# Storing one-hot matrices in the first attention phase of a graph network and loading them in two later phases

**Profiler page.** How to read it: one execution, slowest core, us unless ns; L and a number is a source line. 1 busy time by engine, 2 the same in 40 slices (tenths; PEclk the granted TensorE clock), 3 DMA queues, 4 the chain that set the end, 5 groups by cost and what they waited for, 6 DMA issues and landing times. The chain is left out here.

```text
span 8635.0 us, 165030 instructions
## 1 busy us (share of the span) xinstructions
PE 6635.2 (77%) x31396; PEld 4652.1 (54%) x31397; DVE 5864.4 (68%) x17070; ACT 4302.4 (50%) x13957; POOL 5352.8 (62%) x5301
## 2 busy tenths in 40 slices
PE   0547877778786568888888886069999999999989
PEld 0334444444443445555555554057777777777778
DVE  4357777778786577777777777856666666666633
ACT  0335555555554257778877776523333333333322
POOL 1057777777776177777777776156666666666621
PEclk9767676766667878889888898589999999999999
DMA  3335555555554345555555555644444444444433
GB/s 60 93 105 152 151 154 152 149 151 157 152 152 131 117 134 152 155 153 155 156 154 153 155 156 157 193 123 123 120 123 123 121 122 123 122 121 123 123 109 110
DMA packets 783659, 1173.34 MB, mean 136 GB/s; under 512 B 455521, under 2 KB 545042, under 8 KB 781924
## 3 DMA queue, kind: packets, MB, share of 16 engines
q0 software_dynamic: 266736, 753.44, 31.2%
q1 hardware_dynamic: 516804, 419.48, 16.6%
q10 hardware_dynamic: 80, 0.02, 0.0%
HBM read 1032.44 MB, written 192.74 MB: 142 GB/s over the span
## 5 line engine op out<-in xcount | busy, mean ns | idle before, releaser
L1022 POOL DMA_INDIRECT attend_G<-table,attend_index x3392 | 3411.5, 1006 | 1186.9 <-issue 874.6
L1071 PE MATMUL attend_psP<-attend_G,attend_hot 128*128 128x260 f32 x6656 | 2614.0, 513 | 347.7 <-DVE all_acc L1278 116.9
L1164 ACT ACTIVATE attend_G<-attend_G 128x64 f32<-128x64 f32 x9984 | 2427.2, 336 | 6.8
L1565 POOL DMA_INDIRECT messages_G<-h,messages_index x1696 | 1786.8, 1054 | 853.6 <-PE messages_psP L1619 434.3
L1071 PEld LDWEIGHTS attend_psP<-attend_G,attend_hot 128*128 128x128 f32 x6656 | 1383.3, 239 | 968.7 <-DVE all_acc L1278 416.7
L1278 DVE TENSOR_TENSOR all_acc<-all_acc,attend_psP 128x260 f32 x3120 | 1308.5, 419 | 181.0 <-PE attend_psP L1071 69.2
L1611 PE MATMUL messages_psG<-messages_W,messages_hidden 128*128 128x256 f32 x4992 | 1252.3, 380 | 0.0
L1611 PEld LDWEIGHTS messages_psG<-messages_W,messages_hidden 128*128 128x128 f32 x4992 | 855.4, 191 | 163.8 <-issue 0.3
L1656 ACT ACTIVATE messages_gate<-messages_psG 128x512 f32<-128x512 f32 x624 | 372.6, 597 | 1057.3 <-PE messages_psG L1611 1055.1
L1619 PE MATMUL messages_psP<-messages_G,messages_hot 128*128 128x256 f32 x3328 | 866.2, 383 | 0.0
L1721 DVE TENSOR_TENSOR all_acc<-all_acc,messages_psP 128x256 f32 x1664 | 695.9, 418 | 247.5 <-DVE messages_G L1703 85.7
(11 more groups left out here) (244 smaller groups left out, 7875.1 us busy)
## 6 DMA issues: line engine op xcount, KB each, us to landing
attend_local_b<-local_row SPq DMA_DIRECT2D x212, 512.0 KB
attend_G<-table,attend_index POOLq DMA_INDIRECT x3392
gates<-attend_gate SPq DMA_DIRECT2D x106, 512.0 KB
messages_early<-gates SPq DMA_DIRECT2D x106, 512.0 KB
attr<-in_edge_attr_dram SPq DMA_DIRECT2D x104, 480.0 KB
messages_rbf<-attr SPq DMA_DIRECT2D x1272, 32.0 KB
messages_G<-h,messages_index POOLq DMA_INDIRECT x1696
table<-project_row POOLq DMA_DIRECT2D x48, 520.0 KB, 3.4
```

The source lines that it names most:

```text
L1022: pool.indirect_dma_start(G[:, p, u, :], None, M.table, bass.IndirectOffsetOnAxis(index[:, p, u:u + 1], 0))\
L1071: pe.matmul(psP[:, u % BANKS, 0:ROW], hot[:, p, u, :], G[:, p, u, :], start=True, stop=True).then_inc(summed, 1)
L1164: ins = act.activation(row, row, ACT.Copy, scale=G[:, p, u, h * HW + D:h * HW + HW])
L1565: pool.indirect_dma_start(G[:, p, u, :], None, M.h3, bass.IndirectOffsetOnAxis(index[:, p, u:u + 1], 0))\
```

**Old kernel.**

| what | value |
|---|---|
| median of 3 runs | 8646.88 us (8644.71 to 8648.25) |
| the profiled execution | 8637.02 us, span 8635.0 us |
| mean granted TensorE clock | 0.851 of full speed |
| busy: TensorE, weight loads | 6635.2 us (77%), 4652.1 us (54%) |
| busy: VectorE, ScalarE, GpSimd | 5864.4 us (68%), 4302.4 us (50%), 5352.8 us (62%) |
| DMA | 1173.34 MB, mean 136 GB/s |
| gathers of the attention phases | 3392, 1006 ns each on GpSimd |

**Reference program.**

```python
x: [12500, 256]; src, dst: [200000]; edge_attr_64: [200000, 64]

def gat_conv(h, src, dst, W, al, ar, residual):        # twice
    feat = (h @ W).reshape(N, 4, 64)
    el = sum(feat * al, -1); er = sum(feat * ar, -1)
    e = leaky_relu(el[src] + er[dst], 0.2)
    ex = exp(e - segment_max(e, dst)[dst])
    a = ex / segment_sum(ex, dst)[dst]
    rst = segment_sum(feat[src] * a[:, :, None], dst)
    return elu(rst (+ h if residual))

gate = sigmoid(silu(edge_attr @ W1 + b1) @ W2 + b2)    # the messages
aggr = segment_sum(gate * h[src], dst)
upd = silu(concat([h, aggr]) @ U1 + c1) @ U2 + c2
```

**Change tried.** The first attention phase writes each iteration's 16 one-hot matrices (128 rows of 8 KB, 1 MB) from SBUF to a new DRAM tensor. The second attention phase and the messages phase no longer build them: SyncE loads them from there, in the same two buffers, after the last sum that read the buffer. In the first phase the store is issued ahead of the tables of iteration i + 2; in the other two the load is issued after the tables. The end of the phases waits for the last transfers.

```diff
@@ -932,6 +932,7 @@
                  "bias_linked", "passed_gate"))
             rbf_up = [sem(f"rbf_up{p}") for p in range(2)]
             gate_stored = [sem(f"gate_stored{p}") for p in range(2)]
+        hot_moved = [sem(f"hot_moved{p}") for p in range(2)]
         CREDIT = BANKS
         OWN = U - U // 4
         PAIR = 2
@@ -963,6 +964,12 @@
                 for v in range(QUAD):
                     b = sp.snap(blocks[v], min_val=0, max_val=S.EB - 1)
                     sp.dma_start(rbf[:, p, v, :], M.attr[bass.ds(b * P, P), :]).then_inc(rbf_up[p], 16)
+
+            def hots(i, p):
+                row = M.hot[bass.ds(i * P, P), :]
+                both = hot[:, p, :, :].rearrange("p u e -> p (u e)")
+                out, own = (row, both) if layer == 1 else (both, row)
+                sp.dma_start(out, own).then_inc(hot_moved[p], 16)
 
             sp.dma_start(tile_r, M.tile.rearrange("(o n) -> o n", o=1)).then_inc(tiles_up, 16)
             sp.dma_start(block_r, M.block.rearrange("(o n) -> o n", o=1)).then_inc(tiles_up, 16)
@@ -981,13 +988,19 @@
                 sp.wait_ge(M.attr_up, S.attr_copies * 16)
                 attributes(0, 0)
                 attributes(1, 1)
+            if layer == 2:
+                sp.wait_ge(ready, 1)
+                hots(0, 0)
+                hots(1, 1)
             with sp.Fori(0, NI // 2) as j:
                 for p in range(2):
                     i = j * 2 + p
 
                     sp.wait_ge(gathered[p], j * (16 * U) + 16 * U)
                     sp.wait_ge(shrunk_up, i + 1)
-                    sp.wait_ge(hot_up, 4 * i + 4)
+                    if layer == 1:
+                        sp.wait_ge(hot_up, 4 * i + 4)
+                        hots(i, p)
                     tables(i + 2, p)
                     if gates is not None:
                         sp.wait_ge(gate_turned, i + 1)
@@ -995,6 +1008,9 @@
                         sp.wait_ge(gates_up, 2 * i + 4)
                         sp.dma_start(M.gates[bass.ds(i * P, P), :], gate[:, p, :, :].rearrange("p v f -> p (v f)"))\
                             .then_inc(gate_stored[p], 16)
+                    if layer == 2:
+                        sp.wait_ge(summed, i * U + U)
+                        hots(i + 2, p)
                     if attr is not None:
                         share = bass.ds(i * S.share, S.share)
                         sp.dma_start(M.attr[share, :].rearrange("(a b) f -> a (b f)", a=16),
@@ -1003,6 +1019,10 @@
                 sp.dma_start(M.attr[NI * S.share:S.E, :], attr[NI * S.share:S.E, :]).then_inc(M.attr_up, 16)
             sp.wait_ge(tiles_up, 32)
             for p in range(2):
+                if layer == 1:
+                    sp.wait_ge(hot_up, 4 * NI + 4)
+                    hots(NI + p, p)
+                sp.wait_ge(hot_moved[p], (NI // 2 + 1) * 16)
                 if gates is not None:
                     sp.dma_start(M.gates[(NI + p) * P:(NI + p + 1) * P, :], gate[:, p, :, :].rearrange("p v f -> p (v f)"))\
                         .then_inc(gate_stored[p], 16)
@@ -1111,7 +1131,10 @@
                 for p in range(2):
                     i = j * 2 + p
                     steps = prepare(i + 1, 1 - p, j + p)
-                    pe.wait_ge(hot_up, 4 * i + 4)
+                    if layer == 1:
+                        pe.wait_ge(hot_up, 4 * i + 4)
+                    else:
+                        hold(pe, hot_moved[p], j * 16 + 16, passed_pe)
                     for u in range(U):
                         sums(i, p, u)
                         if gates is not None:
@@ -1176,9 +1199,13 @@
             regs = [dve.alloc_register(f"dve{layer}_tile{u}") for u in range(U)]
             LINKS = 16
 
-            def one_hot(p, j):
-
+            def one_hot(p, j, before=None):
+
+                if layer == 2:
+                    return
                 dve.wait_ge(tables_up[p], j * (16 * TABLES) + 16 * TABLES)
+                if before is not None:
+                    dve.wait_ge(hot_moved[p], before * 16 + 16)
                 for n in range(0, U, U // 4):
                     part = slice(n, n + U // 4)
                     dve.tensor_tensor(hot[:, p, part, :], K.col[:, :].unsqueeze(1).broadcast_to([P, U // 4, P]),
@@ -1302,7 +1329,7 @@
                 for p in range(2):
                     i = j * 2 + p
                     steps = prepare(i + 1, 1 - p, j + p)
-                    hots = one_hot(1 - p, j + p)
+                    hots = one_hot(1 - p, j + p, j if p else None)
                     dve.load(regs, tile_r[0:1, bass.ds(i * U, U)])
                     for u in range(U):
                         add(i, p, u)
@@ -1499,10 +1526,11 @@
         psP = ps("psP", [P, 2, 2, F])
         index_up, tables_up = ([sem(f"{n}{p}") for p in range(2)] for n in ("index_up", "tables_up"))
         gathered = [sem.lasting(f"gathered{p}") for p in range(2)]
-        (lists_up, weights_up, ready, hot_up, turned, rbfT_up, hidden_in, hidden_up, gate_in, gate_up, weighed, summed,
-         added, linked) = (sem(n) for n in (
-             "lists_up", "weights_up", "ready", "hot_up", "attributes_turned", "rbfT_up", "hidden_in", "hidden_up", "gate_in",
-             "gate_up", "weighed", "summed", "added", "dve_linked"))
+        (lists_up, weights_up, ready, turned, rbfT_up, hidden_in, hidden_up, gate_in, gate_up, weighed, summed,
+         added, linked, passed_hot) = (sem(n) for n in (
+             "lists_up", "weights_up", "ready", "attributes_turned", "rbfT_up", "hidden_in", "hidden_up", "gate_in",
+             "gate_up", "weighed", "summed", "added", "dve_linked", "passed_hot"))
+        hot_moved = [sem(f"hot_moved{p}") for p in range(2)]
         gate_free, passed_pool, passed_pe = sem("gate_free"), sem("passed_pool"), sem("passed_pe")
         CREDIT = 4
         TABLES = 2 + U - Q
@@ -1519,6 +1547,9 @@
         @block.sync
         def _(sp):
             regs = [sp.alloc_register(f"sp_block{u}") for u in range(U - Q)]
+            def hots(i, p):
+                sp.dma_start(hot[:, p, :, :].rearrange("p u e -> p (u e)"), M.hot[bass.ds(i * P, P), :]).then_inc(hot_moved[p], 16)
+
             sp.dma_start(tile_r[:, :], M.tile.rearrange("(o n) -> o n", o=1)).then_inc(lists_up, 16)
             sp.dma_start(block_r[:, :], M.block.rearrange("(o n) -> o n", o=1)).then_inc(lists_up, 16)
             for n in range(2):
@@ -1541,18 +1572,23 @@
 
             tables(0, 0)
             tables(1, 1)
+            sp.wait_ge(ready, 1)
+            hots(0, 0)
+            hots(1, 1)
             with sp.Fori(0, NI // 2) as j:
                 for p in range(2):
                     i = j * 2 + p
 
                     sp.wait_ge(gathered[p], j * (16 * U) + 16 * U)
-                    sp.wait_ge(hot_up, i * (U // Q) + U // Q)
                     sp.wait_ge(turned, i * OWN + OWN)
                     sp.wait_ge(weighed, i * (2 * U // Q) + 2)
                     tables(i + 2, p)
+                    sp.wait_ge(summed, i * U + U)
+                    hots(i + 2, p)
             for p in range(2):
                 sp.wait_ge(tables_up[p], (NI // 2 + 1) * 16 * TABLES)
                 sp.wait_ge(index_up[p], (NI // 2 + 1) * 16)
+                sp.wait_ge(hot_moved[p], (NI // 2 + 1) * 16)
 
         @block.gpsimd
         def _(pool):
@@ -1632,7 +1668,8 @@
                             turn(n2.number, n2.p, n2.s, n2.j)
                         if n1:
                             second(n1.number, 0, n1.slot)
-                        pe.wait_ge(hot_up, q + 1)
+                        if s == 0:
+                            hold(pe, hot_moved[p], j * 16 + 16, passed_hot)
                         sums(q, p, s, 0)
                         if n2:
                             first(n2.number)
@@ -1707,11 +1744,6 @@
                 dve.wait_ge(weighed, 2 * q + c + 1)
                 dve.sem_inc(gate_free, 1)
 
-            def one_hot(p, s):
-
-                dve.tensor_tensor(hot[:, p, s * Q:s * Q + Q, :], K.col[:, :].unsqueeze(1).broadcast_to([P, Q, P]),
-                                  local_c[:, p, s * Q:s * Q + Q].unsqueeze(2).broadcast_to([P, Q, P]), ALU.is_equal).then_inc(hot_up, 1)
-
             def add(q, c, s, regs):
                 for v in range(2 * c, 2 * c + 2):
                     t = dve.snap(regs[s * Q + v], min_val=0, max_val=S.NT - 1)
@@ -1722,8 +1754,6 @@
 
             turn(0)
             dve.wait_ge(tables_up[0], 16 * TABLES)
-            for s in range(U // Q):
-                one_hot(0, s)
             for c in range(2):
                 weigh(0, c, 0, 0, 0, None)
             with dve.Fori(0, NI // 2) as j:
@@ -1740,7 +1770,6 @@
                         weigh(q + 1, 0, *at, n1)
                         if s == 0:
                             dve.wait_ge(tables_up[1 - p], (j + p) * (16 * TABLES) + 16 * TABLES)
-                        one_hot(1 - p, s)
                         if n1:
                             freed(q + 1, 0)
```

(1 more changed line is left out.)

**Effect.** The edit cost 5.1% of the run time.

The kernel with the change takes 9086.17 us (median of 4 runs, 9079.89 to 9094.31) against 8646.28 us before (median of 4 runs too): a ratio of 1.0509, 95% interval 1.0491 to 1.0527. The profiled execution has a span of 9078.1 us.

| phase | before | after | difference |
|---|---|---|---|
| first attention phase (stores) | 2185.2 us | 2394.2 us | +209 us |
| second attention phase (loads) | 2269.2 us | 2501.4 us | +232 us |
| messages (loads) | 2579.8 us | 2579.2 us | -1 us |

The account below looks back on a forecast made before the run. The prediction saw no engine full in the second attention phase, with the gather loop's floor close beneath, and TensorE nearly full in messages. Terms -45 - 20 + 15 + 3 (filling and draining) = -47 us gave 8600 us, range 8490 to 8700.

Parts of the forecast that it names:

- The first attention phase: First attention phase: no saving, and a 1 MB store ahead of the index list of its tight gathers: +15 us.
- some slack: First attention phase: the index list behind the 1 MB store was said to have some slack; no size given.
- The second attention phase: Second attention phase: 94 us gain at best, half given back through the gather loop's floor: -45 us.
- VectorE's relief: Second attention phase: 2.7 us less VectorE work per iteration, worth 0.9 us at best, 94 us over the phase.
- TensorE's wait of 0.64 us for the last one-hot matrix: Second attention phase: this direct wait per iteration was counted as saved, within the 0.9 us at best.
- The floor of the gather loop: Second attention phase: 16 gathers issued one at a time on GpSimd take about 20.6 us of a 21.8 us iteration.
- The messages phase: Messages phase: TensorE nearly full, so 2.7 us less on VectorE touches only small waits: -20 us.
- The strongest way to the other side: Both attention phases: late index lists idle GpSimd 0.5 us per iteration, 104 us against 20 gained: 8730 us; no own chance.

**Why the prediction was wrong.**

The main cause of the 440 us: each attention iteration issued its transfer of 1 MB at its seam, when the last gathers of one block were still under way and the index list of the next was about to be fetched. Moved by 7 to 8 us, to when the gathers have landed (medians: from 0.6 us ahead of the list to 6.1 us behind it in the first phase, from 0.8 us ahead to 7.6 us behind in the second), the same transfers cost nothing: 8638.39 us against 8635.97 before (ratio 1.0007, 0.9994 to 1.0020), where the change took 9086.17.

How it works out, by the traces. The gathers are a ring over two iterations: index list, 16 gathers on GpSimd (some 20 us), landing, then the softmax steps that free the next tables. With the change GpSimd waited 2.1 us per iteration for the list in the first attention phase and 1.7 in the second, and the last gathers of a block landed 5.8 to 6.0 and 5.4 us after their issue where they had taken 3.3 to 3.6 and 3.1 to 3.4. That is 4.5 and 3.9 us more in a ring of two iterations, so 2.2 and 2.0 us per iteration by this count; measured were 209/104 = 2.0 and 232/104 = 2.2. The agreement is an argument only: the wait for the list alone would match about as well, and in the first phase it is not the whole, as the step below shows. That the moment of the transfers decides is shown by the run with all of them moved. That it is their bytes at that moment is shown by size: with a sixteenth of the bytes (one matrix of 16, the others left out) at the change's own place the first phase took 2230.0 us and, in another run, the second 2268.2.

Step by step:

- The first attention phase was to save nothing and, as the list has some slack, to lose 15 us to the store. It cost 209 us. The slack was put down without a number. There was hardly any: behind the store the list landed some 4.3 us after its issue in place of 1.9, and was issued 0.6 us behind the store, and GpSimd waited 2.1 us for it, which leaves under 1 us of slack (an estimate from these numbers). And three things hung on that moment, not one: the list, the landing of the last gathers, and VectorE's load of 16 registers, which went from 1.10 to 2.93 us. Neither of the two that were mended one at a time gave the time back. With the register load moved away (back at 1.1 us) the phase took 2390.6 us, 4 less; with the list issued ahead of the store it took 2441.8 us, 48 more, while the register load took 3.70 us and the last gathers landed 6.3 to 6.4 us after their issue; with the store behind all tables, which mends both (the last gathers still landed late, 4.1 us by the median), 2320 to 2327 us; with the store held until the gathers had landed, 2183.2 us, as before the change (2185.2).
- The second attention phase was to gain 94 us at best from VectorE's relief and to give half of it back: -45 us. It cost 232 us, the largest miss. The list behind the load was named, but with half a microsecond in each iteration as the worst case; the wait for it alone was 1.7 us, and the later landing of the gathers was in no term. With the load issued after the tables, all bytes moved, the phase took 2291.1 us; with the load held until the gathers had landed 2269.1 us, against 2269.2 before. With a sixteenth of the bytes at the change's own place it took 2268.2 us. So the relief itself was mis-sized too: with the contention gone and VectorE spared 2.7 us of every 21.8 us iteration, the phase gained 0.1 us. TensorE's wait of 0.64 us for the last one-hot matrix did vanish, and it was given back: in the same 1200 us TensorE was busy 1025.79 us in place of 979.97 at a granted clock of 0.84 in place of 0.89, and VectorE's waits for its sums rose from 38.4 to 101.2 us. Whether the lower clock is the reason or goes along with it was not tried; across the runs it did not go with the phase's time (0.88 with 2291.1 us, 0.86 with 2268.2). The floor of the gather loop, put at 20.6 us, was by its own rows (888.6 + 216.0)/55 = 20.1 us.
- The messages phase was to gain 20 us. The phase took 2579.2 us in place of 2579.8. TensorE was at full clock and its busy time per window did not move (200.51 in place of 200.53 of 216 us); VectorE's saved time became waiting. The megabyte did no harm there: GpSimd waited for an index list once, at the start of the phase (11.6 us, 11.7 before). There was neither gain nor loss to be had.
- The strongest way to the other side was that the index lists land late behind the 1 MB transfers: 8730 us. The mechanism was the right one, as far as it went, and its size, 0.5 us per iteration, was a quarter of what the phases show (2.0 and 2.2 us). The order in the diff was there to show it: in both phases the list is issued right behind the megabyte.

The Trainium skill, page "DMA: Bandwidth & Descriptors", section "Queues, rings and completion order", says that each DMA engine takes the queue rows that have work in turn, a packet at a time, and consumes one ring's descriptors in order. The traces fit both halves: in the first phase the list, on the queue of the megabyte, took some 4.3 us to land behind it and 1.9 us where it was issued ahead of it (5.4 us behind the load in the second phase), and the gathers, on another queue, were slowed but not stopped (3.3 to 3.6 us became 5.8 to 6.0).

What stays open. What share the list, the landing of the gathers and the register load each have was not parted, as they moved together in most runs. The megabyte was issued on the list's own queue in every run; whether another queue would spare the list at the old moment was not tried. With a sixteenth of the bytes in the change's own order the first phase still took 2230.0 us, 45 more than before; which wait or issue costs that was not separated. And the second phase sits at two levels, 2268 to 2269 us and 2291 to 2292 us, by the moment of the load's issue and not by its bytes (a sixteenth loaded after the first sum of the iteration took 2291.6 us, all bytes at the same place 2291.1 and 2291.9, all bytes 1.2 us later, behind the landing of the gathers, 2269.1; a sixteenth ahead of the list 2268.2). Why that place costs 22 us is open.

**What to carry to other kernels.**

A large transfer added to a loop has a moment, not only a size: look at the DMA share in slices much shorter than an iteration, find where the latency-bound transfers (an index list, the last gathers of a block) stand, and issue the large one behind a wait that says they have landed. A mean DMA share of 0.53 or 0.60 tells nothing of it; 0.64 at the right moment was free. Work taken from an engine that is busy 79% of the time pays only where a wait that ends last shrinks, and the wait that vanishes (0.64 us here) may come back as another.

**What the runs showed of the hardware.**

- A register load from SBUF by VectorE's sequencer (16 registers) took 1.10 us with no large store beside it, and 2.93 us (median, up to 3.72) when a store of 1 MB out of SBUF had been issued some 1.2 us earlier; with a store of 64 KB at the same place it took 1.10 us; 3.70 us (up to 4.22) in the run with the index list issued ahead of that store. At the same moment SyncE's issue of two tables took 1.00 and 0.92 us (medians) in place of 0.36 and 0.38. TensorE's load of the same 16 registers, some 6 us later in the iteration, stayed at 1.11 us. The slow load counts as "issue" in the waits, which hides it; the line's own records show it.
- The load of 1 MB into SBUF in the second attention phase left the same register load at 1107 ns. It was a load in place of a store, and it stood a little later in the iteration, so which of the two spared it is open.
